# The experts' first bias and activation moved from two engines to one

**Profile.** How to read it: one execution, slowest core, us unless ns; L and a number is a source line. 1 busy time by engine, 2 the same in 40 slices (tenths; PEclk the granted TensorE clock), 3 DMA queues, 4 the chain that set the end, 5 groups by cost and what they waited for, 6 DMA issues and landing times.

```text
span 418.6 us, 13355 instructions
## 1 busy us (share of the span) xinstructions
PE 387.3 (93%) x4810; PEld 325.3 (78%) x4810; DVE 250.6 (60%) x930; ACT 215.4 (51%) x488; POOL 182.4 (44%) x266
## 2 busy tenths in 40 slices
PE   8869999899999999999998899996999999999970
PEld 7646778578777777778776687985899999999960
DVE  0355666666877787777778845667444343343682
ACT  1535556446655665666465445643445555555510
POOL 1212235245354435443544264763764555545431
PEclk9999999999999999999999999999999999999995
DMA  7997054526444754464353131210322222225863
GB/s 218 300 336 222 29 103 92 118 77 202 134 89 171 188 124 112 152 185 140 85 182 114 31 78 39 67 51 26 85 72 63 78 77 64 78 65 182 276 219 115
DMA packets 48206, 52.73 MB, mean 126 GB/s; under 512 B 15504, under 2 KB 35280, under 8 KB 48144
## 3 DMA queue, kind: packets, MB, share of 16 engines
q1 hardware_dynamic: 43120, 41.58, 34.9%
q0 software_dynamic: 4768, 10.28, 8.1%
q10 hardware_dynamic: 272, 0.26, 0.2%
HBM read 42.62 MB, written 9.74 MB: 125 GB/s over the span
## 4 chain that ended last, share of the span: by engine, by line
PE 78%; DMA 8%; DVE 6%; issue 3%; ACT 2%; POOL 1%; DVEq 1%; SPq 1%; ACTq 0%; POOLq 0%
PE xa L1549 15%; PE sa L1340 6%; PE turn L1316 6%; PE gp L1605 5%; PE sa L1605 5%; PE sa L1290 4%; PE xa L1340 4%; PE xa L1438 3%; PE xa L1453 3%; PE sa L1405 3%; PE sa L1508 3%; PE xa L1290 3%; PE xa L1466 3%; PE turn L1576 2%; PE turn L1290 2%
## 5 line engine op out<-in xcount | busy, mean ns | idle before, releaser
L1549 PE MATMUL xa<-ctxT,ctx_in 128*128 128x128 f32 x624 | 77.6, 275 | 2.9 <-DVE ctxT L1214 2.9
L1549 PEld LDWEIGHTS xa<-ctxT,ctx_in 128*128 128x128 f32 x624 | 76.1, 192 | 5.2 <-DVE ctxT L1214 3.3
L671 POOL DMA_INDIRECT choice_rows<-exp_scaled,ids x39 | 39.3, 1007 | 55.4 <-DVE exp_scaled L1244 53.0
L582 POOL TENSOR_TENSOR var_eps<-mean_var,eps 128x1 f32<-128x1 f32 x48 | 10.0, 208 | 90.5 <-DVE mean_var L857 88.6
L708 ACT COPY ctxT<-turn 128x512 f32<-128x512 f32 x64 | 37.3, 589 | 20.9 <-PE turn L1316 20.9
L660 POOL DMA_INDIRECT ctxT<-normed_rows,ids x39 | 38.2, 981 | 18.3 <-issue 10.3
L823 ACT COPY ctx_in<-w 128x1024 f32 x39 | 40.6, 1046 | 10.9 <-issue 6.9
L1214 DVE TENSOR_TENSOR ctxT<-xa,b_cols 128x512 f32<-128x512 f32 x39 | 27.0, 692 | 29.5 <-PE xa L1549 22.9
L628 POOL DMA_INDIRECT slots<-slot_row,place_slot x32 | 32.1, 1003 | 11.2 <-issue 10.2
L829 ACT COPY ctxT<-turn 128x256 f32<-128x256 f32 x39 | 14.5, 372 | 42.9 <-PE turn L1290 38.0
L1316 PE MATMUL turn<-cst,ctx_in 128*128 128x128 f32 x224 | 33.9, 276 | 0.5 <-DMA ctx_in<-in_ctx 0.5
(11 more groups left out here) (191 smaller groups left out, 830.4 us busy)
## 6 DMA issues: line engine op xcount, KB each, us to landing
ctx_in<-in_ctx SPq DMA_DIRECT2D x14, 1024.0 KB, 6.4
w<-in_W SPq DMA_DIRECT2D x16, 512.0 KB, 5.0
x_in<-in_x SPq DMA_DIRECT2D x16, 128.0 KB, 3.0
ctx_last<-in_ctx SPq DMA_DIRECT2D x16, 128.0 KB
w<-in_ctx SPq DMA_DIRECT2D x2, 1024.0 KB, 10.1
normed_rows<-xn SPq DMA_DIRECT2D x16, 128.0 KB, 1.9
ctx_in<-choice_rows SPq DMA_DIRECT2D x8, 256.0 KB, 3.5
out<-x SPq DMA_DIRECT2D x8, 256.0 KB, 2.5
```

The source lines that it names most:

```text
L671: nc.gpsimd.indirect_dma_start(out=choice_rows, out_offset=bass.IndirectOffsetOnAxis(ap=ids[:, t.slot, 2:3], axis=0), in_=exp_scaled[:, t. ...
L1549: last = mm(xa[t.pair][:, m * P:(m + 1) * P], w1_now[:, t.pair, k, m * P:(m + 1) * P], xgT[:, t.pair, k], start=(k == 0), stop=(k == DC - 1))
```

**Starting point.**

| what | value |
|---|---|
| median of 3 runs | 422.27 us (420.65 to 426.65) |
| the profiled execution's own time | 420.44 us |
| its span in the trace | 418.6 us |
| TensorE busy | 387.3 us, 93% of the span |
| VectorE busy | 250.6 us, 60% |
| ScalarE busy | 215.4 us, 51% |
| GpSimd busy | 182.4 us, 44% |

**Computes.**

```python
logits = x_flat @ gate_W
gates = softmax(logits)
tk_g, tk_i = top_k(gates, 2)
...
for e in range(E):                                # 8 experts
    h = relu(x_flat @ W1[e] + b1[e])              # 256 -> 512
    out = out + cw[:, e:e + 1] * (h @ W2[e] + b2[e])   # 512 -> 256
```

**Modification.** ScalarE's activation reads the first product in PSUM and takes the bias as its own per-partition operand. Since one operation takes one column of biases and a tile has four, there are four operations of 128 x 128. ScalarE reads the tile's expert from the table for that. VectorE's bias add, its buffer and its semaphore are gone, and the signal that the relu is done also hands the PSUM bank back. One relu (tile 3) stands one place earlier in ScalarE's list. The loop's second product has a wait of its own for the PSUM bank that it writes.

```diff
-        widths = (RING * D, 2 * D, 2 * D, 2 * HID, 2 * HID)
+        widths = (RING * D, 2 * D, 2 * D, 2 * HID)
...
             def relu(t):
+                if isinstance(t.i, int) and t.index() == 0:
+                    act.wait_ge(exp_b_in, (E + HID // P) * 16)
+                e = act.value_load(table[0:1, 0, bass.ds(t.index(), 1)], min_val=0, max_val=E - 1)
                 if isinstance(t.i, int) and 2 <= t.index() < EARLY:
                     act.wait_ge(s["exp_ps"], t.count(2))
-                act.wait_ge(s["hid_biased"], t.count())
-                nc.scalar.activation(hid_relu[:, t.pair], hid[:, t.pair], ACT.Relu).then_inc(s["hid_ready"], 1)
+                act.wait_ge(s["hid_ps"], t.count())
+                for m in range(HID // P):
+                    last = nc.scalar.activation(hid_relu[:, t.pair, m], xa[t.pair][:, m * P:(m + 1) * P], ACT.Relu,
+                                                bias=b1_cols[:, bass.ds(e, 1), m])
+                last.then_inc(s["hid_ready"], 1)
...
-                (current_w1, early(5)), (gates_exp, group(14)), (expert_xT, early(6)), (current_w1, early(6)), (self_yT, group(15)),
-                (relu, early(3)), (relu, early(4)), (current_w1, early(7)), (expert_xT, early(7)), (norm3T, group(15)),
+                (current_w1, early(5)), (gates_exp, group(14)), (expert_xT, early(6)), (relu, early(3)), (current_w1, early(6)), (self_yT, group(15)),
+                (relu, early(4)), (current_w1, early(7)), (expert_xT, early(7)), (norm3T, group(15)),
                 (gates_exp, group(15)), (relu, early(5)), (current_w1, early(8)), (expert_xT, early(8)), (expert_xT, early(9)),
                 (relu, early(6)), (current_w1, early(9)), (expert_xT, early(10)), (relu, early(7)), (current_w1, early(10)),
...
-            def hidden(t):
-                if isinstance(t.i, int) and t.index() == 0:
-                    dve.wait_ge(exp_b_in, (E + HID // P) * 16)
-                e = expert_of(t)
-                if isinstance(t.i, int) and 2 <= t.index() <= EARLY:
-                    dve.wait_ge(s["hid_ready"], t.count(2))
-                dve.wait_ge(s["hid_ps"], t.count())
-                nc.vector.tensor_tensor(hid[:, t.pair].unsqueeze(1), xa[t.pair][:].rearrange("p (e c n) -> p e c n", e=1, c=HID // P),
-                                        b1_cols[:, bass.ds(e, 1)].unsqueeze(3).broadcast_to([P, 1, HID // P, P]), ALU.add).then_inc(s["hid_biased"], 1)
...
             def step(t, following, after, ahead):
-                if following is not None:
-                    hidden(following)
                 expert_out(t)
...
-                    pe.wait_ge(s["hid_biased"], t.count(2))
+                    pe.wait_ge(s["hid_ready"], t.count(2))
                 pe.wait_ge(s["w1_ready"], t.count())
...
                 e = expert_of(t)
+                pe.wait_ge(s["exp_out_ready"], t.count(2))
                 pe.wait_ge(s["hid_ready"], t.count())
```

More of the change, by code:

```diff
@@ L352, in perceiver_layer @@
         reused = ctxT[:].rearrange("p g b c s -> p (g b c s)")
-        widths = (RING * D, 2 * D, 2 * D, 2 * HID, 2 * HID)
-        xg, xgT, exp_out, hid, hid_relu = (reused[:, sum(widths[:n]):sum(widths[:n + 1])] for n in range(len(widths)))
+        widths = (RING * D, 2 * D, 2 * D, 2 * HID)
+        xg, xgT, exp_out, hid_relu = (reused[:, sum(widths[:n]):sum(widths[:n + 1])] for n in range(len(widths)))
         xg = xg.rearrange("p (t d) -> p t d", t=RING)
@@ L357, in perceiver_layer @@
         exp_out = exp_out.rearrange("p (t d) -> p t d", t=2)
-        hid = hid.rearrange("p (t c n) -> p t c n", t=2, c=HID // P)
         hid_relu = hid_relu.rearrange("p (t c n) -> p t c n", t=2, c=HID // P)
@@ L409, in perceiver_layer @@
                  "table_step table_ready "
-                 "xgT_ps xgT_ready w1_ready hid_ps hid_biased hid_ready exp_ps exp_out_ready exp_scaled_ready first_added combined")
+                 "xgT_ps xgT_ready w1_ready hid_ps hid_ready exp_ps exp_out_ready exp_scaled_ready first_added combined")
         rows_stored = [sem("rows_stored0"), sem("rows_stored1")]
@@ L1262, in _ @@
                 (mean2, group(15)), (slot_rows, group(12)), (routed_sum, group(12)), (norm3, group(13)), (normed2, group(15)),
-                (mean3, group(13)), (gate_places, group(12)), (normed3, group(13)), (hidden, early(0)), (keys_first, group(15)),
+                (mean3, group(13)), (gate_places, group(12)), (normed3, group(13)), (keys_first, group(15)),
                 (logits_largest, group(13)), (keys_second, group(15)), (self_sums, group(14)), (gate_sum_of, group(13)),
                 (own_places, group(12)), (own_slots, group(12)), (queries_of, group(15)), (self_scaled, group(14)), (gates_of, group(13)),
-                (expert_out, early(0)), (largest_gates, group(13)), (hidden, early(1)), (self_largest, group(15)), (self_end, group(14)),
@@ L1267, in _ @@
[L1267 to L1270, removed]
+                (expert_out, early(0)), (largest_gates, group(13)), (self_largest, group(15)), (self_end, group(14)),
@@ L1271, in _ @@
+                (less_largest, group(15)), (largest_experts, group(13)), (norm3, group(14)), (mean3, group(14)),                 (weights_sum, group(13)), (normed3, group(14)), (chosen_rows, group(13)), (routed_rows, group(13)), (gate_places, group(13)),
+                (expert_out, early(1)), (logits_largest, group(14)), (own_places, group(13)), (self_sums, group(15)),
+                (slot_rows, group(13)), (gate_sum_of, group(14)), (self_scaled, group(15)), (gates_of, group(14)),
                 (routed_sum, group(13)), (largest_gates, group(14)), (largest_experts, group(14)), (weights_sum, group(14)),
@@ L1272, in _ @@
                 (expert_out, early(2)), (own_slots, group(13)), (self_end, group(15)), (norm3, group(15)), (chosen_rows, group(14)),
-                (mean3, group(15)), (slot_rows, group(14)), (routed_rows, group(14)), (hidden, early(5)), (normed3, group(15)),
+                (mean3, group(15)), (slot_rows, group(14)), (routed_rows, group(14)), (normed3, group(15)),
                 (gate_places, group(14)), (routed_sum, group(14)), (expert_out, early(3)), (own_places, group(14)),
-                (logits_largest, group(15)), (hidden, early(6)), (gate_sum_of, group(15)), (gates_of, group(15)), (own_slots, group(14)),
+                (logits_largest, group(15)), (gate_sum_of, group(15)), (gates_of, group(15)), (own_slots, group(14)),
@@ L1276, in _ @@
                 (largest_gates, group(15)), (largest_experts, group(15)), (weights_sum, group(15)), (chosen_rows, group(15)),
                 (slot_rows, group(15)), (routed_rows, group(15)), (expert_out, early(4)), (gate_places, group(15)), (own_places, group(15)),
-                (own_slots, group(15)), (hidden, early(7)), (last_stages, group(15)), (expert_out, early(5)), (last_table, group(15)), (hidden, early(8)),
-                (hidden, early(9)), (expert_out, early(6)), (hidden, early(10)), (routed_sum, group(15)), (expert_out, early(7)),
@@ L1280, in _ @@
-                (hidden, early(11)), (expert_out, early(8)), (expert_out, early(9)), (expert_out, early(10)), (hidden, early(12)),
-                (expert_out, early(11)))
+                (own_slots, group(15)), (last_stages, group(15)), (expert_out, early(5)), (last_table, group(15)),                 (expert_out, early(6)), (routed_sum, group(15)), (expert_out, early(7)),
+                (expert_out, early(8)), (expert_out, early(9)), (expert_out, early(10)),                 (expert_out, early(11)))
```

**After the run.** New time over old: 1.0118, so slower.

The kernel became slower, by about 1%. The median is 428.28 us (four executions, 424.18 to 429.87) against 421.46 us for the kernel before (four executions, one more than in the table ahead of the prediction): a recorded ratio of 1.0118, 95% interval 1.0076 to 1.0161. Ten more executions of the unaltered change on another occasion (experiment 5) gave 427.28 us against 423.71 us, 1.0074 (1.0030 to 1.0118). The ratios are those recorded from the fast executions alone (one of 1314.59 us in experiment 1 and one of 690.06 us of the kernel before are thus left out), and they are not the quotients of the medians beside them. Both say slower: by the two ratios the loss is 3 to 5 us, by the medians 3.6 and 6.8 us.

A forecast was written before the change was run, and what follows sets the result against it. TensorE was taken to set the loop's pace at 3.74 us a tile, unchanged; in the run-up, new waits 0.7 + 1.7 + 1.2 + 1.2 less 3.3 us freed gave +1.5 us, so 423.8 us, range 419 to 427.5.

The forecast's parts named there:

- The loop keeps its time: 27 loop tiles: ScalarE's 2.7 us a tile plus register loads stays under TensorE's 3.74, so time is unchanged.
- The stall behind VectorE's table goes: Run-up: TensorE's 2.86 us stall behind VectorE's table, and 0.49 us earlier, are freed: 3.3 us gained.
- 0.7 + 1.7 + 1.2 + 1.2: Run-up: new TensorE waits in us before tiles 8, 9, 10 and 11, for the PSUM bank ScalarE's activation hands back.
- The 1.7: Before tile 9: wait for tile 10's transposed rows, then tile 7's activation, about 0.37 + 1.25 us.
- what moves is the run-up of tiles 7 to 12: Ahead of the loop: only these tiles' time changes, 3.3 us gained against new waits, net +1.5 us, paid once.
- The price of one relu, 1.25 us for four operations: ScalarE, per tile: four operations of about 0.31 us replace one of 0.63, 1.25 us in all.
- The strongest way to the other side: Run-up: activations done under TensorE's other work, table stall vanishes whole, time 418.9 us; no separate chance given.
- The rival that ScalarE's longer work is to blame: Posed with the experiments: ScalarE's 1.14 us in place of 0.63, plus a register load, causes the loss; no chance given.

The follow-up runs named there:

- experiment 5: The change unaltered, ten more executions beside the kernel before on one chip: 427.28 us against 423.71 us, ratio 1.0074.
- experiment 1: Kernel before, with ScalarE's relu as four zero-bias operations plus expert read; VectorE keeps bias add and bank release: 423.08 us, ratio 1.0034.

**Why the prediction was right in kind and short in size.**

The forecast was slightly slower, +1.5 us (423.8 us), within 419 to 427.5. The kernel became slower by 3 to 5 us as the recorded ratios have it (1.0118, with medians of 428.28 against 421.46 us; in a second comparison 1.0074, 427.28 against 423.71 us). The median of 428.28 us itself lies 0.8 us above the range; 1.0118 times 421.46 us is 426.4 us, within it, and so is 427.28 us. The profiled executions differ by 3.6 us of span, more than twice the forecast.

**The main cause** is that the PSUM bank of the first product is handed back late in the run-up to the loop. It used to be freed by VectorE's bias add and is now freed by ScalarE's activation, which stands in ScalarE's list behind copies that themselves wait for TensorE and which, for tiles 2 to 11, also waits until the second product two tiles earlier has freed the place for its result. TensorE stood 7.8 us before seven first products, waiting for that activation; before, it stood 2.9 us before one. With four activations moved ahead of such copies, and the work of every engine unchanged, 3.1 of the 7.8 us were left and the time was 420.38 us, ratio 0.9972 against the kernel before; with four places in place of two for its results, and no other order, 6.7 were left and the time was 428.17 us, ratio 1.0110; with seven activations moved ahead and the four places, none were left and the time was 418.43 us, ratio 0.9916.

**The loop keeps its time: right.** It was argued that ScalarE's 2.7 us a tile, and the reading of the expert's number, stay under TensorE's 3.74. The loop ran at 3.73 us a tile before and after (but for one tile of 3.88), and a kernel with the change in the loop alone took 420.97 us, ratio 0.9973.

**The stall behind VectorE's table goes: right.** The forecast counted 3.3 us as freed. The 2.86 us before tile 10, and the 0.49 us before the second product of tile 6, are gone from the trace after.

**The new waits, "0.7 + 1.7 + 1.2 + 1.2" for tiles 8 to 11: right in place, short in size, and not all.** This is the step that failed. Those four measured 1.07, 1.94, 1.33 and 1.33, 5.67 us in place of 4.8. Before tiles 8 and 9 the sum left out the reading of the expert: ScalarE idled 0.34 and 0.33 us between the copy and the activation, where before the change the relu followed such a copy without idle. (The 1.7 was 0.37 + 1.25, which is 1.62.)

The larger fault was to say that what moves is the run-up of tiles 7 to 12, and to look for new waits before tiles 8 to 11 only. The same trap is set earlier: the relu of tile 2 stands behind the copy of tile 4's transposed rows, that of tile 3 (two entries earlier in the list than before the change, not one) behind the copy of tile 6's, and TensorE waited 1.10 us before tile 4 and 0.71 before tile 5. It is set once more at the end, where the relu of tile 10 stands behind the copy of tile 12's rows: 0.27 us before tile 12. That is 2.1 us that the sum did not have.

The experts' part lost 5.5 us in the profiles. The stalls before first products give 4.9 of it (7.8 in place of 2.9), and some 0.6 is the 0.1 us more that a group takes after a stall, with six stalls more. A second product waits 1.0 us for its longer relu where 0.47 us was idle before, but the idle time before second products fell in all, by 0.3 us. Against this, 1.0 us is gained at the end, where the last bias add no longer stands behind VectorE's sums. The forecast did not have that term either; it hid a part of what the sum lacked, and that is luck.

**The price of one relu, 1.25 us for four operations: near enough.** It measured 1.14 us, and some 0.33 us of idle for reading the expert where the relu follows a copy. The Trainium skill's page "ScalarE: Activation LUTs" (section "What ACT_TABLE_LOAD costs") gives 280 ns + 0.833 ns an element for an operation with a bias per partition, and 93 ns of overlap from one to the next. An estimate from that page is 387 ns for one operation and 1.27 us for four; the trace has 368 ns and 1.14 us, and decides.

**"The strongest way to the other side", the activations done under TensorE's other work and 418.9 us: real, but not in this list.** In the order of the change it did not happen; with the list reordered and four places for the results it did, at 418.43 us. That the two numbers agree is in part luck: the forecast's 418.9 us had nothing for the 1.0 us gained at the end, and the kernel before took 421.78 us beside this one, not the 422.27 us that the forecast started from.

**The rival that ScalarE's longer work is to blame** falls. With the four operations and the register load on ScalarE, but VectorE still adding the bias and freeing the bank, ScalarE was busy 238.3 us, more than the 233.3 us of the change, no first product waited for it, and the kernel took 423.08 us, ratio 1.0034 (0.9995 to 1.0073). A part of up to 0.7% is not excluded by that time; but with the same work and a better order the loss was gone.

The Trainium skill's page "Perfetto Trace Analysis" (section "Tensor Engine Instruction (MATMUL, LD_WEIGHTS)") says that ScalarE, VectorE and GpSimd work their queues strictly in order. The trace agrees: ScalarE idled 2.29 us until 287.33 ahead of the copy of tile 10's rows, although the next entry, the relu of tile 7, had had its data since about 282 and a free place for its result since about 286.2.

**What to carry to other kernels.**

Before an operation is moved to another engine, look at what its end releases, and then at what stands ahead of it in the new engine's list; if an entry there waits for the very engine that the release serves, the wait can go round in a circle and end up on that engine. A busy share does not show this: ScalarE was idle 45% of the span, and 2.29 us shortly ahead of the relu that cost most. When an engine's list is hand-made, go through all of it for the one pattern found, not through the stretch that already has a stall in it, and expect two locks on one release: here a deeper buffer alone gave back 1.1 of the 7.8 us of stalls (and none of the time), a better order of four entries alone 4.7, and the buffer with a better order of seven all of it. Whether the order of seven alone would have done was not tried.

**What the runs showed of the hardware.**

A stall of TensorE can cost more than its length. The same 2.8 to 2.9 us stall stands before tile 10 in the profiles of three kernels: the kernel before, one in which ScalarE runs four activations but VectorE still adds the bias, and one with the change in the loop alone. The first product behind it, 16 matmuls, took 2.05, 3.53 and 3.18 us. The stretches behind the stall show the granted clock (us of the span; its length, busy times of PE, PEld, DVE, ACT and POOL with counts; granted clock, DMA share, GB/s), first of the kernel before, then of the one with the change in the loop alone:

```profile
291.60:293.00 1.40, 1.39 (x12) 1.39 (x13) 0.88 (x2) 0.63 (x1) 0.00 (x0) 1.00 0.07 7
293.00:295.00 2.00, 2.00 (x13) 1.83 (x13) 1.35 (x4) 1.04 (x1) 0.97 (x1) 1.00 0.09 6
```

```profile
292.00:294.00 2.00, 2.00 (x11) 2.00 (x11) 0.78 (x2) 0.00 (x0) 0.84 (x1) 0.50 0.08 6
294.00:295.00 1.00, 1.00 (x4) 0.82 (x3) 0.73 (x2) 0.82 (x1) 0.69 (x2) 0.51 0.31 98
295.00:300.00 5.00, 5.00 (x33) 4.59 (x33) 1.54 (x5) 1.91 (x3) 3.37 (x4) 1.00 0.34 91
```

After equal stalls the clock stayed at 2.4 GHz in one profile and was at 1.2 GHz for about 3 us in the other; the third kernel shows the drop too (0.50 from 292.7 to 294 us, 0.54 from 294 to 296). The seven stalls of the change, 1.94 us at most, were followed by no such drop in either of its two profiles. Executions of one kernel also spread by their mean clock: of ten of the change, the four from 429.1 us up had 0.977 to 0.979, and the six others, 424.6 to 427.9 us, 0.982 to 0.992. The kernel before spread alike on the same occasion (421.0 to 423.7 us at 0.981 to 0.986, 424.6 to 426.3 us at 0.973 to 0.979), so this is not what the change cost, though it is of the same size. What decides when the clock drops was not tried.
